# Start of an outer-product contraction: products of the first four chunks' first 1,024 columns ahead of their rests, weights split two chunks at a time

**Profiler page.** How to read it: one execution, slowest core, us unless ns; L and a number is a source line. 1 busy time by engine, 2 the same in 40 slices (tenths; PEclk the granted TensorE clock), 3 DMA queues, 4 the chain that set the end, 5 groups by cost and what they waited for, 6 DMA issues and landing times.

```text
span 710.5 us, 7749 instructions
## 1 busy us (share of the span) xinstructions
PE 703.0 (99%) x3088; PEld 578.3 (81%) x3088; DVE 612.5 (86%) x319; ACT 281.9 (40%) x179; POOL 0.2 (0%) x4
## 2 busy tenths in 40 slices
PE   8999999999999999999999999999999999999997
PEld 5788888888888888888888888888888888888885
DVE  7999999889888888888888889888888988888851
ACT  4454444433443343334334433443344334334421
POOL 0000000000000000000000000000000000000000
PEclk9999999999999999999999999999999999999999
DMA  9920202011020200202012010020101202000003
GB/s 348 362 90 30 89 13 77 30 50 68 30 84 4 89 30 30 89 0 89 30 30 89 17 71 30 30 89 30 59 30 35 83 30 69 20 30 0 1 1 118
DMA packets 11528, 44.16 MB, mean 62 GB/s; under 512 B 1408, under 2 KB 1408, under 8 KB 9600
## 3 DMA queue, kind: packets, MB, share of 16 engines
q1 hardware_dynamic: 10656, 42.47, 17.1%
q10 hardware_dynamic: 864, 1.57, 0.7%
HBM read 41.94 MB, written 2.10 MB: 62 GB/s over the span
## 4 chain that ended last, share of the span: by engine, by line
PE 97%; DVE 2%; DMA 1%; ACT 0%; issue 0%; SPq 0%
PE acc L365 97%; DVE z L284 1%; DVE zl L293 1%; DMA w_raw<-w_first 1%; ACT zh L231 0%; DVE wl L299 0%; DVE x_rot L357 0%; ACT wh L195 0%; SPq L133 0%
## 5 line engine op out<-in xcount | busy, mean ns | idle before, releaser
L204 ACT CAST zh<-z 128x2048 fp32r<-128x2048 f32 x120 | 229.9, 1916 | 382.6 <-PE acc L365 355.1
L275 DVE TENSOR_TENSOR zl<-z,zh 128x2048 fp32r<-128x2048 f32 x120 | 274.8, 2290 | 73.5 <-ACT zh L204 73.4
L365 PE MATMUL acc<-zh,wh 128*128 128x512 f32 x1024 | 275.9, 390 | 1.4 <-ACT zh L231 1.4
L365 PE MATMUL acc<-zh,wl 128*128 128x512 f32 x1024 | 275.4, 389 | 0.0
L267 DVE TENSOR_TENSOR z<-x_rot 128x2048 f32<-128x2048 f32 x120 | 274.2, 2285 | 0.0
L365 PE MATMUL acc<-zl,wh 128*128 128x512 f32 x1024 | 255.8, 389 | 0.0
L365 PEld LDWEIGHTS acc<-zh,wh 128*128 128x128 f32 x1024 | 191.9, 188 | 42.4 <-ACT zh L231 2.6
L365 PEld LDWEIGHTS acc<-zh,wl 128*128 128x128 f32 x1024 | 192.3, 188 | 40.1
L365 PEld LDWEIGHTS acc<-zl,wh 128*128 128x128 f32 x1024 | 192.2, 188 | 40.0
L299 DVE TENSOR_TENSOR wl<-w_raw,wh 128x1024 fp32r<-128x1024 f32 (+2 forms) x34 | 39.3, 1156 | 0.9 <-ACT wh L195 0.9
L195 ACT CAST wh<-w_raw 128x1024 fp32r<-128x1024 f32 (+2 forms) x34 | 33.9, 997 | 2.6 <-DMA w_raw<-w_first 2.6
(11 more groups left out here) (2 smaller groups left out, 0.2 us busy)
## 6 DMA issues: line engine op xcount, KB each, us to landing
w_raw<-w_pieces SPq DMA_DIRECT2D x31, 512.0 KB, 3.3
x_rot<-x_rows SPq DMA_DIRECT2D x15, 1024.0 KB, 4.8
x_rot<-x_halves SPq DMA_DIRECT2D x13, 512.0 KB, 12.5
x_rot<-x_quarters SPq DMA_DIRECT2D x9, 256.0 KB, 5.4
out_t<-x_rot ACTq DMA_DIRECT2D x4, 256.0 KB, 3.4
out_t<-x_rot SPq DMA_DIRECT2D x4, 256.0 KB, 3.6
x_rot<-x_quarters ACTq DMA_DIRECT2D x1, 256.0 KB, 3.2
w_raw<-w_first SPq DMA_DIRECT2D x1, 256.0 KB, 4.3
```

The costliest lines, as they stand in the source:

```text
L204: nc.scalar.copy(zh[:, j % RING, :], z[:, j % RING, :]).then_inc(zh_ready, 1)
L275: nc.vector.tensor_tensor(zl[:, j % RING, :], z[:, j % RING, :], zh[:, j % RING, :].bitcast(f32), ALU.subtract).then_inc(zl_ready, 1)
L365: return nc.tensor.matmul(acc[:, h, cols(n)], wj, zz[:, j % RING, cols(n)], start=start, stop=stop)
```

**Old kernel.**

| | before |
|---|---|
| median of 3 runs | 712.41 us (712.39 to 712.51) |
| the profiled execution's own time | 712.56 us |
| span of the profile | 710.5 us |
| TensorE busy | 703.0 us, 99% |
| VectorE busy | 612.5 us, 86% |
| ScalarE busy | 281.9 us, 40% |
| cast of 128x512 by ScalarE, in the first 45 us | 0.61 to 0.62 us |
| share of TensorE in the chain that ended last | 97% |

**Computes.**

```python
# x0, x: (2048, 128); W: (256, 128, 128); b: (256,)
outer = x0[:, :, None] * x[:, None, :]
out = jnp.einsum('bfp,ofp->bo', outer, W) + b
return out[:, :, None]
```

**Change tried.** In units 0 to 7 VectorE takes all eight products before the first rest, and TensorE does the high products of all eight units and then their eight low ones. The first group's weights are loaded and split as four pairs of chunks (before: one chunk, one chunk, two, four). The first pair is the first transfer on ScalarE's queue, its rest is VectorE's first operation on data, and unit 0 of x is loaded by SyncE. Units 8 to 19 run with the rests further behind the products. The other groups are unchanged but for the counts they wait for.

```diff
+PAIR = 2
+PAIRS = CHUNKS // PAIR
...
         def load_first_w(queue, i):
-            j0, j1 = FIRST_LOADS[i]
-            queue.dma_start(w_raw[:, 0, j0:j1], w_first[i]).then_inc(first_w_loaded[i], DMA)
+            slot, j = divmod(i * PAIR, PIECE)
+            queue.dma_start(w_raw[:, slot, j:j + PAIR], w_first[i]).then_inc(first_w_loaded[i], DMA)
...
             for u, (j, first, last) in enumerate(UNITS):
                 if j == 0:
                     load_unit(sync, x0_rot[:, 0, first:last], x0_quarters, x0_halves, u)
-                if u > 0:
-                    load_unit(sync, x_rot[:, j, first:last], x_quarters, x_halves, u)
-                if u == 0:
-                    load_first_w(sync, 0)
+                load_unit(sync, x_rot[:, j, first:last], x_quarters, x_halves, u)
+                if u == 2:
+                    load_first_w(sync, 1)
                 if u == 2 * PIECE - 1:
-                    load_w(0, 1)
+                    load_first_w(sync, 2)
+                if u == 2 * PIECE:
+                    load_first_w(sync, 3)
...
-            load_unit(act, x_rot[:, 0, 0:NB], x_quarters, x_halves, 0)
-            load_first_w(act, 1)
-            for u, (j, first, last) in enumerate(UNITS):
-                if u < len(FIRST_STEPS):
-                    act.wait_ge(first_w_loaded[u // 2], DMA)
-                    round_w(*FIRST_STEPS[u], 0)
+            def round_pair(i):
+                act.wait_ge(first_w_loaded[i], DMA)
+                slot, j = divmod(i * PAIR, PIECE)
+                round_w(j, j + PAIR, slot)
+
+            def round_unit(u):
+                j, first, last = UNITS[u]
                 act.wait_ge(z_ready, u + 1)
                 if slot_free(u):
                     act.wait_ge(chunk_multiplied, slot_free(u))
                 nc.scalar.copy(zh[:, j % RING, first:last], z[:, j % RING, first:last]).then_inc(zh_ready, 1)
-                if u == SPLIT_SECOND:
-
-                    act.wait_ge(w_loaded[1], DMA)
-                    round_w(0, PIECE, 1)
+
+            load_first_w(act, 0)
+            round_pair(0)
+            for u in range(len(UNITS)):
+                round_unit(u)
+                if u == 2:
+                    round_pair(1)
+                if u == 2 * PIECE - 1:
+                    round_pair(2)
+                if u == 2 * PIECE + 2:
+                    round_pair(3)
...
-            for u in range(len(UNITS)):
-                if u == 0:
-                    unit_product(0)
-                if u < len(FIRST_STEPS):
-                    dve.wait_ge(wh_ready, u + 1)
-                    w_rest(*FIRST_STEPS[u], 0)
-                if u == 0:
-                    unit_rest(0)
-                    unit_product(1)
-                    continue
-                if u < len(UNITS) - 1:
-                    unit_product(u + 1)
-                else:
+            def pair_rest(i):
+                dve.wait_ge(wh_ready, i + 1)
+                slot, j = divmod(i * PAIR, PIECE)
+                w_rest(j, j + PAIR, slot)
+
+
+            pair_rest(0)
+            for u in range(PIECE):
+                unit_product(u)
+            pair_rest(1)
+            for u in range(PIECE, 2 * PIECE):
+                unit_product(u)
+            for u in range(PIECE + 1):
+                unit_rest(u)
+            unit_product(8)
+            unit_rest(5)
+            pair_rest(2)
+            unit_product(9)
+            unit_rest(6)
+            unit_rest(7)
+            unit_product(10)
+            unit_rest(8)
+            unit_product(11)
+            pair_rest(3)
+            for u in range(9, len(UNITS)):
+                unit_rest(u)
+                if u + 3 < len(UNITS):
+                    unit_product(u + 3)
+                elif u + 3 == len(UNITS):
                     dve.wait_ge(x0_loaded[1], DMA)
                     outer_product(1, 0, 1)
-                unit_rest(u)
-                if u == SPLIT_SECOND:
-                    dve.wait_ge(wh_ready, splits_ready(0, PIECE))
-                    w_rest(0, PIECE, 1)
...
-            def unit_high(u, w_step):
-
+            def unit_pass(w, zz, u, start=False):
                 j, first, last = UNITS[u]
-                blocks = range(first // NB, last // NB)
-                pe.wait_ge(zh_ready, u + 1)
-                if w_step:
-                    pe.wait_ge(wh_ready, w_step)
-                for h in range(HALVES):
-                    for n in blocks:
-                        product(wh, zh, j, h, n, start=(j == 0))
-                if w_step:
-                    pe.wait_ge(wl_ready, w_step)
-                for h in range(HALVES):
-                    for n in blocks:
-                        product(wl, zh, j, h, n)
-
-            def unit_low(u):
-                j, first, last = UNITS[u]
-                pe.wait_ge(zl_ready, u + 1)
                 for h in range(HALVES):
                     for n in range(first // NB, last // NB):
-                        done = product(wh, zl, j, h, n)
-                done.then_inc(chunk_multiplied, 1)
-
-            for u in range(len(UNITS)):
-                if u < len(FIRST_STEPS):
-                    unit_high(u, u + 1)
-                elif u == SECOND_PIECE:
-                    unit_high(u, splits_ready(0, PIECE))
-                else:
-                    unit_high(u, 0)
-                if u > 0:
-                    unit_low(u - 1)
-            unit_low(len(UNITS) - 1)
+                        done = product(w, zz, j, h, n, start=start)
+                return done
+
+            def high_wh(u):
+
+                pe.wait_ge(zh_ready, u + 1)
+                if u in (0, 2, 2 * PIECE, 2 * PIECE + 2):
+                    pe.wait_ge(wh_ready, UNITS[u][0] // PAIR + 1)
+                unit_pass(wh, zh, u, start=(UNITS[u][0] == 0))
+
+            def high_wl(u):
+                if u in (0, 2, 2 * PIECE, 2 * PIECE + 2):
+                    pe.wait_ge(wl_ready, UNITS[u][0] // PAIR + 1)
+                unit_pass(wl, zh, u)
+
+            def low(u):
+                pe.wait_ge(zl_ready, u + 1)
+                unit_pass(wh, zl, u).then_inc(chunk_multiplied, 1)
+
+            for u in range(2 * PIECE):
+                high_wh(u)
+                high_wl(u)
+            for u in range(2 * PIECE):
+                low(u)
+            high_wh(8)
+            high_wl(8)
+
+            high_wh(9)
+            high_wl(9)
+            for u in range(10, len(UNITS)):
+                high_wh(u)
+                low(u - 2)
+                high_wl(u)
+            low(len(UNITS) - 2)
+            low(len(UNITS) - 1)
```

More of the change, by code:

```diff
@@ L46 @@
          + [(j, HALF, BATCH) for j in range(PIECE, CHUNKS)])
-FIRST_STEPS = [(0, 1), (1, 2), (2, PIECE)]
-FIRST_LOADS = [(0, 2), (2, PIECE)]
-SECOND_PIECE = 2 * PIECE
+PAIR = 2
+PAIRS = CHUNKS // PAIR
 FIRST_PIECE_DONE = 4 * PIECE
-SPLIT_SECOND = SECOND_PIECE - 3
 WARM_UP = 16
@@ L62, in splits_ready @@
 def splits_ready(g, j):
-    return len(FIRST_STEPS) + g * PIECES + j // PIECE
+    return PAIRS + (g - 1) * PIECES + j // PIECE + 1
 def slot_free(u):
@@ L95, in build @@
     acc = nc.alloc_psum_tensor("acc", [P, HALVES, BATCH], f32)
-    first_w_loaded = [nc.alloc_semaphore(f"first_w{i}_loaded") for i in range(len(FIRST_LOADS))]
+    first_w_loaded = [nc.alloc_semaphore(f"first_w{i}_loaded") for i in range(PAIRS)]
     unit_loaded = [nc.alloc_semaphore(f"unit{u}_loaded") for u in range(len(UNITS))]
@@ L208, in next_wh @@
                 slot = (j + 1) // PIECE % PIECES
-                act.wait_ge(w_loaded[slot], DMA * (g + 1))
+                act.wait_ge(w_loaded[slot], DMA * (g + (j + 1) // CHUNKS))
                 act.wait_ge(chunk_multiplied, steps_done(g, j - PIECE))
@@ L471 @@
     w_first = np.ascontiguousarray(
-        w_diag.reshape(-1, 2, P, H_NEXT)[:PIECE // 2].transpose(0, 2, 1, 3))
+        w_diag.reshape(-1, PAIR, P, H_NEXT)[:PAIRS].transpose(0, 2, 1, 3))
     bias_cols = np.ascontiguousarray(np.asarray(L0_rec_b).reshape(HALVES, P).T)
```

**Predicted.** TensorE bounds the kernel; only the start, with about 2.5 us lost, can change. VectorE's 10.8, 2.3 and 0.8 us from 5.4 end near 19.3, leaving TensorE level at 20.36: 712.5 us, range 711.4 to 713.8.

**After the run.** The kernel needs nearly the same time, 0.16% more.

The changed kernel takes 713.63 us (median of 20 executions, 712.45 to 714.96) against 712.51 us before (712.26 to 712.78, 20 executions). The ratio is 1.0016, with a 95% interval of 1.001 to 1.0022: slower by 1.1 us, and by more than the uncertainty. The profiled execution took 713.43 us, with a span of 711.3 us.

What follows compares the result with a forecast made beforehand.

Steps and rivals of the forecast that it cites:

- slower ruled less likely: Whole kernel: chance 0.18 of slower by over 0.2%, against 0.72 for within 0.2% and 0.10 for faster.
- TensorE's first product near 6.8, 0.3 us later: Start: weights landed by about 4.3, then cast and first rest, put z near 5.4 and TensorE's first product near 6.8.
- the slower case that rested on late weights: Start: first weights landing only near 5.5 move pair rest, z products and rests by about 1.2 us, giving 713.7 us.
- The gaps are collected into one: First eight units: TensorE's gaps become one wait of almost 2 us ahead of the seventh unit's low products, not removed.
- The last rest ends near 19.3: VectorE, first eight units: the eighth rest, behind two 1,024-column products, ends near 19.3 and the 48th product near 19.9.
- the sum: VectorE from 5.4: eighteen short operations (10.8 us), two long ones (2.3 us), some 0.8 us of waits.
- At 20.36 TensorE stands again at about its 50th product: End of the start: TensorE is level with the kernel before at 20.36, and nothing limits it from there.
- More should the collected wait make the granted clock fall: TensorE's single wait: in the late-weights case, a clock fall there would add to 713.7 us; no size given.

**Why the prediction was right or wrong.**

The main cause of the 1.1 us is the place of three rests on VectorE. TensorE does all eight low products before the ninth unit, and the last three need rests that stand behind VectorE's product for the ninth unit, two of them behind the tenth unit's as well, 1.14 us each. TensorE idles 1.6 us there in the trace. With those three rests alone moved ahead of the two products, the kernel took 711.96 us against 713.63. A second, smaller cause is that all transfers of x went to one queue: with one of them alone put back on ScalarE's queue it took 712.63 us, and with both edits 711.22 us, less than the 712.51 us before the change. The intervals of 712.63 and 713.63 us overlap, and so do those of 711.22 and 711.96 us; the two comparisons point the same way. The forecast had the wait and priced it to come out even; what it did not have is that VectorE's chain to the last of these rests took 1.4 us longer, most of it since x landed late.

- **The forecast: 712.5 us, most likely within 0.2%, slower ruled less likely.** The measured 713.63 us is 0.16% slower; it is inside the range of 711.4 to 713.8, but near its end. The forecast was that TensorE would come out even, and it came out 1.45 us late in the trace; that the time still fell within 0.2% owes something to the width of that band.
- **"TensorE's first product near 6.8, 0.3 us later."** Right: 6.82 us against 6.49. The weights landed early enough for a cast at 4.17 us, so the slower case that rested on late weights did not come.
- **"The gaps are collected into one."** Right in kind and place: one wait ahead of the seventh unit's low products, forecast at almost 2 us; 1.6 us in the trace, and 0.57 us between weight loads for the sixth unit.
- **"The last rest ends near 19.3."** This is the term that was mis-sized: it ended at 20.74 us. The prediction counted 10.8 us of short operations, 2.3 us of long ones and 0.8 us of waits, mostly for a cast, from 5.4 us on, 13.9 us; the rows show 15.31 us from 5.43 us. The operations kept their pitch: five rests in a row took 3.10 us, 0.60 us from start to start. What the sum left out was x. It landed late for the second and the fourth product (waits of 0.72 and 0.65 us), and the fifth to the eighth product, 2.71 us in a row, started 0.67 us apart; with both edits the same four took 2.49 us, 0.60 us apart. The chain that ended last runs through a transfer of x, landed 6.09 us behind its issue at 4.02 us, into these four. Counted from start to start against 0.60 us, late x cost about 1.9 us, 1.1 us more than all the waits of the prediction. Another 0.2 us passed before the ninth unit's product, whose place in the ring is free only with the fifth rest, and 0.1 us is the last rest's own length of 0.69 us.
- **"At 20.36 TensorE stands again at about its 50th product."** It follows from that term and falls with it: the 49th began at 21.36 us, 1.45 us behind the kernel before.
- **"More should the collected wait make the granted clock fall."** The prediction gave this as an aside without a size, and a longer wait does it. With three operations, 1.8 us of work, added on VectorE inside the wait the kernel took 716.46 us; the same with TensorE kept busy on zeros took 714.65 us. The trace of the first shows the clock at 0.50 from 21 us to about 27 us, that is 1.2 of 2.4 GHz, with TensorE idle for 3.41 us up to 21.71 us, and at 1.00 throughout in the other. So 1.8 us were paid for the fall, beyond the wait itself. The Trainium skill ("TensorE: Matmul & The Clock Gate", Part 1: The HAM clock gate) says that the throttled state is the default and that activity releases it; the trace agrees in that the clock fell while TensorE idled and rose again while it worked.
- **How much of the 1.1 us is the clock** stays open. Zeros in the change's own wait gave 713.15 us, 0.64 us above before; the filled longer wait took 2.33 us more than before beside it (712.32 us), and without the 1.8 us of added work 0.53 us is left. So by estimate about half of the 1.1 us goes with the fall. A mean clock of 0.996 appears in six of the 31 executions of the two kernels that leave the 1.6 us wait open, and in none of the 33 where it was filled or made shorter. Against that, 713.15 us has an interval that overlaps with the change's, and no profile shows a fall behind the shorter wait. The changed kernel's eight executions with a mean clock of 1.000 took 712.45 to 713.43 us and the five with 0.996 took 714.02 to 714.96 us, but with zeros in the wait one execution took 714.05 us at a clock of 1.00 up to 707 us, because the first weights and x landed late (the ninth unit began at 22.05 us instead of 21.36). So late transfers alone can make a slow execution.
- **What the sum could not see:** it took the chain's total as fixed and concluded that a reordering can only move gaps. With the three rests ahead VectorE's operations were the same ones, and the ninth unit started at 19.36 us instead of 21.36 (0.58 us of that from x, which landed earlier in that execution), since TensorE had low products to do while VectorE made the ninth unit's z. Order decides what TensorE has in hand during VectorE's long operations.

**What to carry to other kernels.**

When one engine feeds another with two kinds of work, list for each consumer operation which producer operation it waits for and how much consumer work is ready by then; the producer's total alone gives a floor, not the time. Put short operations that release work at once ahead of long ones whose product is needed later. Ask also at what rate the new order wants its transfers: doing one kind of work first can want the data of that kind faster than they come. Several short gaps that become one long one can cost more than their sum, when the consumer's clock falls in the long one, as it did here in a wait of 3.41 us.

**What the runs showed of the hardware that was not expected.**

- Products taken ahead of the rests want x faster than it came. One product of 512 columns reads 256 KB of new x, and at 0.60 us a product that is 437 GB/s by estimate; from 9 to 15 us the profiles of all kernels show 398 to 413 GB/s. In the changed kernel four such products in a row started 0.67 us apart. The kernel before did a rest, of a product or of weights, between two products and shows no wait for x behind its first product.
- A load moved from SyncE's to ScalarE's queue, with the same bytes, went with 1.0 us less here (713.63 to 712.63 us), and with the rests moved too with 0.7 us less (711.96 to 711.22 us). What the rows show is issue time: a transfer costs the queue about 0.45 us, and with one fewer ahead of it the second pair of weights was issued at 2.12 us instead of 2.60 us. The Trainium skill ("DMA: Bandwidth & Descriptors", Rules for kernel authors) says that spreading transfers over engines does not add bandwidth and only saves issue time; the rows agree, since the rates from 9 to 15 us are about the same with and without the move (398 to 407 and 401 to 413 GB/s). With all of x's loads on one queue VectorE shows waits for x between 0.45 and 1.61 us in five profiles; with one load moved it shows 0 and 0.49 us in two.
- The low DMA rate of about 200 GB/s from 3.9 to 5.4 us, which the changed kernel's profile shows, did not come from having one queue: with the same transfers on the same queues the run with only the rests moved had 294 GB/s or more in that stretch. It varies between executions, and why stays open.
- The end of the stores took 4.3 to 5.0 us behind VectorE's last start, in profiles of kernels whose code there is the same. A single span is no measure of a 1 us effect; why it varies was not tried.
